# Row attention in float32: projections on row halves and attention computed turned on four column strips, in place of full-width matmuls and transposes

## The chip, the cores and the metric

The kernel runs on one core of a Trainium2 chip. The metric is the device time of one execution in microseconds; the runs of the kernel before took 3831.87 us in the median of three (3828.67 to 3832.68). A profile of one further execution is what the rows below are read from.

## The reference

The whole computation is a small two-layer tower on 64 sequences of 256 tokens with 64 channels: n-gram embeddings, row attention, a causal attention with dense experts, a state-space layer, and a sparse mixture of experts. The change is inside the row attention alone. `s` and `t` run over the 64 sequences, `l` over the 256 positions; attention is over sequences, with one set of weights for all positions (the logits are summed over `l` and `c`).

```python
mn = layernorm(m) * gamma + beta                        # m: (64, 256, 64)
v = (mn @ Wv).reshape(N, L, H, C)                       # 8 heads of 32
g = sigmoid(mn @ Wg + bg).reshape(N, L, H, C)
att = softmax(einsum('slhc,tlhc->sth', q, k) * scale, axis=1)
o = einsum('sth,tlhc->slhc', att, v) * g
h = h + o.reshape(N, L, H * C) @ Wo + bo
```

All of it is float32.

## The kernel before

`build` runs the stages one after another, each in its own block with a barrier behind it: `embed_and_logits` gathers the embeddings into H, keeps the normalized rows turned in YT and sums the logits; `row_softmax` makes MIX; `row_attention_out` (L362) computes values, gates, attention and the output projection, and adds them to H and stores H to `h1` in DRAM; then come `causal_attention`, `dense_experts`, `mamba` and `sparse_experts`.

H holds 128 tiles of 128 rows; a tile is two positions of all 64 sequences. YT holds 64 *pairs*: for pair i, partitions 0 to 63 are the 64 channels of one tile and 64 to 127 those of the other, and the 128 columns are the rows of the tiles. MIX is, for each of the 8 heads, a 128 x 128 matrix with the 64 x 64 attention weights twice on its diagonal, so that one matmul mixes both positions of a tile.

For a pair `row_attention_out` before does:

- `project` (L475): four matmuls of 256 columns, all over 128 partitions. The weight `wvg` has the values' and gates' columns for tile j in its own 64 partitions and zeros in the other 64. GpSimd has copied the pair from YT to `yt` (L406).
- ScalarE copies the values out of PSUM (L414); VectorE adds the bias to the gates (L445), ScalarE takes their sigmoid (L418).
- `attend` (L483): per head one matmul, MIX as the weight and the values of both tiles (64 columns) as data.
- VectorE multiplies by the gates (L450).
- `turn` (L489): four transposes on TensorE, and ScalarE's copy out of PSUM (L422).
- `out_rows` (L499): four matmuls of 64 columns with the turned result as the weight and `wo` as data, summed in twos.
- once for two pairs, VectorE adds the bias and H (L455, L458), and the sync engine issues two stores (L396).

The order on TensorE is written out by hand: a loop over 31 turns does attend and the next project for each of two pairs, then both turns, then both out_rows. Every engine has its own program; `kit.hold` (L99) is a semaphore wait followed by an increment of a semaphore that nobody waits for. The barrier behind the stage is in `Kit.clear` (L70), which also clears its semaphores.

Two other places of the kernel already use forms that the changed stage takes up. The causal attention multiplies on four column strips of TensorE (L818: weights of 32 columns, `tile_position=(0, 32 * h)`, 128 columns of data) and on two row halves (L799 and L800: 64 partitions each, 256 columns of data). The dense experts multiply on two row halves with 512 columns (L1251 and L1252).

Of the kernel before, what the change touches and what calls it, by code (L numbers as in the profile page):

```python
# [40 lines left out]
class Kit:  # L41
# [11 lines left out]
    def sb(self, ctx, name, shape, dt=F32):  # L53
        return ctx.enter_context(self.nc.sbuf_tensor(name, shape, dt))
# [44 lines left out]
    def hold(self, eng, sem, value):  # L99

        eng.wait_ge(sem, value)
        eng.sem_inc(self.held, 1)
# [257 lines left out]


def row_attention_out(nc, kit, a, H, YT, MIX, h1):  # L362
    N = TILES // 2
    with ExitStack() as c:
        sb = lambda n, s, d=F32: kit.sb(c, n, s, d)
        sem = lambda n: kit.sem(c, n)
        ident = sb("ident3", [P, P])
        wvg = sb("wvg", [P, 2, 512])
        wo = sb("wo", [P, 2, D])
        bg = sb("bg", [P, 256])  # L370
        bo = sb("bo", [P, D])
        yt = sb("yt3", [P, 2, P])
        v = sb("v", [P, 2, 2, 256])
        gz = sb("gz", [P, 2, 2, 256])
        og = sb("og", [P, 2, 2, 256])
        ogt = sb("ogt", [P, 2, 2, 2, P])
        res = sb("res3", [P, 4, D])
# [4 lines left out]
        w_in, yt_ready, vg_done, v_out, gz_out, sig = (sem(n) for n in ("w_in3", "yt_ready3", "vg_done", "v_out", "gz_out", "sig"))  # L382
        o_done, og_out, t_done, ogt_out, h_done, h_out, stored = (sem(n) for n in ("o_done", "og_out", "t_done3", "ogt_out", "h_done", "h_out", "stored3"))
        block = kit.block(c)

        @block.sync
        def _(sp):
            for dst, src in ((ident[:], a["ident"]), (wvg[:], a["attn_wvg"]), (wo[:], a["attn_wo"]),
                             (bg[:], a["attn_bg"].to_broadcast([P, 256])), (bo[:], a["attn_bo"].to_broadcast([P, D]))):
                sp.dma_start(dst, src).then_inc(w_in, 16)  # L390
            with sp.Fori(0, N // 2) as i:

                kit.hold(sp, h_out, i * 2 + 2)

                for l2 in range(2):
                    sp.dma_start(h1.rearrange("s (lp l2) d -> l2 s lp d", l2=2)[l2][:, bass.ds(i * 4, 4), :],  # L396
                                 H[64 * l2:64 * l2 + 64, bass.ds(i * 4, 4), :]).then_inc(stored, 16)
            sp.wait_ge(stored, 16 * N)

        @block.gpsimd  # L400
        def _(pool):
            with pool.Fori(0, N // 2) as i:
                for b in range(2):

                    kit.hold(pool, vg_done, i * 2 + b + 1)
                    pool.tensor_copy(yt[:, b, :], YT[:, bass.ds(i * 2 + b, 1), :].rearrange("p a t -> p (a t)")).then_inc(yt_ready, 1)  # L406

        @block.scalar  # L410
        def _(act):
            def values(i, b):
                kit.hold(act, vg_done, i * 2 + b + 3)
                act.activation(v[:, b], ps_vg[:, b, 0], ACT.Copy).then_inc(v_out, 1)  # L414

            def gates(i, b):
                kit.hold(act, gz_out, i * 2 + b + 1)
                act.activation(gz[:, b], gz[:, b], ACT.Sigmoid).then_inc(sig, 1)  # L418

            def turned(i, b):  # L420
                kit.hold(act, t_done, i * 2 + b + 1)
                act.activation(ogt[:, b].rearrange("p l k t -> p (l k t)"), ps_t[:].rearrange("p l k t -> p (l k t)"), ACT.Copy).then_inc(ogt_out, 1)  # L422

            values(0, 0)
            gates(0, 0)
            values(0, 1)
            with act.Fori(0, N // 2 - 1) as i:
                gates(i, 1)
                values(i + 1, 0)
                gates(i + 1, 0)  # L430
                values(i + 1, 1)
                turned(i, 0)
                turned(i, 1)
            gates(N // 2 - 1, 1)
            turned(N // 2 - 1, 0)
            turned(N // 2 - 1, 1)

        @block.vector
        def _(dve):
            dve.sem_inc(vg_done, 2)  # L440
            dve.wait_ge(w_in, 80)

            def gates(i, b):
                kit.hold(dve, vg_done, i * 2 + b + 3)
                dve.tensor_tensor(gz[:, b], ps_vg[:, b, 1], bg[:].unsqueeze(1).to_broadcast([P, 2, 256]), ALU.add).then_inc(gz_out, 1)  # L445

            def gated(i, b):
                kit.hold(dve, sig, i * 2 + b + 1)
                kit.hold(dve, o_done, i * 2 + b + 1)
                dve.tensor_tensor(og[:, b].rearrange("p l (h c) -> p h l c", h=8), ps_o[:, b], gz[:, b].rearrange("p l (h c) -> p h l c", h=8), ALU.mult).then_inc(og_out, 1)  # L450
                dve.drain()

            def residual(i):
                kit.hold(dve, h_done, i * 2 + 2)
                dve.tensor_tensor(res[:], ps_h[:], bo[:].unsqueeze(1).to_broadcast([P, 4, D]), ALU.add)  # L455
                dve.drain()
                hh = H[:, bass.ds(i * 4, 4), :]
                dve.tensor_tensor(hh, hh, res[:], ALU.add).then_inc(h_out, 2)  # L458

            gates(0, 0)  # L460
            gates(0, 1)
            with dve.Fori(0, N // 2 - 1) as i:
                for b in range(2):
                    gated(i, b)
                    gates(i + 1, b)
                residual(i)
            gated(N // 2 - 1, 0)
            gated(N // 2 - 1, 1)
            residual(N // 2 - 1)

        @block.tensor
        def _(pe):
            pe.wait_ge(w_in, 80)

            def project(i, b):  # L475
                kit.hold(pe, yt_ready, i * 2 + b + 1)
                for j in range(2):
                    for k in range(2):

                        mm = pe.matmul(ps_vg[:, b, k, j, :], yt[:, b, :], wvg[:, j, 256 * k:256 * k + 256], start=True, stop=True)  # L480
                mm.then_inc(vg_done, 1)

            def attend(i, b):  # L483
                kit.hold(pe, v_out, i * 2 + b + 1)
                for h in range(8):
                    mm = pe.matmul(ps_o[:, b, h], MIX[:, h, :], v[:, b, :, 32 * h:32 * h + 32], start=True, stop=True)
                mm.then_inc(o_done, 1)

            def turn(i, b):  # L489
                kit.hold(pe, og_out, i * 2 + b + 1)  # L490
                if b == 1:

                    kit.hold(pe, ogt_out, i * 2 + 1)
                for l in range(2):
                    for k in range(2):
                        mm = pe.transpose(ps_t[:, l, k, :], og[:, b, l, 128 * k:128 * k + 128], ident[:])
                mm.then_inc(t_done, 1)

            def out_rows(i, b):  # L499
                kit.hold(pe, ogt_out, i * 2 + b + 1)  # L500
                for l in range(2):
                    for k in range(2):
                        mm = pe.matmul(ps_h[:, 2 * b + l, :], ogt[:, b, l, k, :], wo[:, k, :], start=(k == 0), stop=(k == 1))
                mm.then_inc(h_done, 1)

            project(0, 0)
            project(0, 1)
            with pe.Fori(0, N // 2 - 1) as i:
                for b in range(2):
                    attend(i, b)  # L510

                    kit.hold(pe, gz_out, i * 2 + b + 1)
                    project(i + 1, b)
                turn(i, 0)
                turn(i, 1)
                out_rows(i, 0)
                out_rows(i, 1)
            last = N // 2 - 1
            attend(last, 0)
            attend(last, 1)  # L520
            turn(last, 0)
            turn(last, 1)
            out_rows(last, 0)
            out_rows(last, 1)

# [1965 lines left out]
```

## Time and profile before

| | |
|---|---|
| median of 3 runs | 3831.87 us (3828.67 to 3832.68) |
| profiled execution, its own time | 3828.29 us |
| span of its profile | 3826.5 us |
| TensorE busy (share of the span) | 2544.0 us (66%) |
| VectorE busy | 2059.1 us (54%) |
| GpSimd busy | 1787.9 us (47%) |
| ScalarE busy | 1304.6 us (34%) |
| mean granted TensorE clock | 0.775 of full speed |

The span begins with the first instruction and ends with the last; the execution's own time has 1.8 us more around it. The kernel is a chain of stages with barriers between them, so the shares over the whole span mix stages with different bounds, and a stage is read in its own window. A matmul in float32 leaves two records on TensorE (a transpose one), each with a load of its weights (PEld) ahead of it. The records are pipelined: a record's duration is its latency, and what one costs in a stream is the distance from its start to the next start. In the order of time, equal neighbours are merged into one row with their count.

### The profile page before, as it was taken

The page shows a single profiled execution, that of the slowest core. Times are in us where ns is not written, and L with a number is a line of the kernel's source. Part 1 is how long each engine was busy: PE and PEld are TensorE (multiplying, and loading weights), DVE is VectorE, ACT ScalarE, POOL GpSimd, SP SyncE. Part 2 cuts the span into 40 slices and gives each one's busy share as a digit, 9 for nine tenths or more (in the row PEclk, how much of TensorE's full clock was granted, in tenths as well). Part 3 has the DMA queues.
Part 4 walks back from the last instruction along what each step waited for, and adds up shares of the span by engine and source line. Part 5 has one row for each costly group of instructions (what it writes and reads, how often), then busy time and mean ns, then how long its engine had stood idle before and what let it go on. Part 6 is the DMA issues. An engine that isn't in the chain of part 4 may idle for free. (4 is left out here: it accounts for less than half of the span.)

```text
span 3826.5 us, 67415 instructions
## 1 busy us (share of the span) xinstructions
PE 2544.0 (66%) x17436; PEld 1645.3 (43%) x17436; DVE 2059.1 (54%) x4833; ACT 1304.6 (34%) x2512; POOL 1787.9 (47%) x1767
## 2 busy tenths in 40 slices
PE   2555559996888886999999963444313433189980
PEld 1333338886666662333333321222112323088880
DVE  2222223332788884666666647788775887211114
ACT  0111113322566662444444444555532111022220
POOL 6777730000333332333333225665551677577772
PEclk9777779998899998999999986666655555565565
DMA  1111110000100003000000001111210000154444
GB/s 28 24 25 24 25 22 11 11 12 19 31 12 0 0 1 127 0 0 0 0 0 0 0 15 75 68 66 57 87 55 24 22 26 25 42 133 125 129 120 133
DMA packets 195656, 150.69 MB, mean 39 GB/s; under 512 B 123383, under 2 KB 167701, under 8 KB 190451
## 3 DMA queue, kind: packets, MB, share of 16 engines
q1 hardware_dynamic: 118364, 91.32, 8.1%
q0 software_dynamic: 30720, 29.62, 3.3%
q10 hardware_dynamic: 46487, 28.82, 2.6%
q8 instruction: 28, 0.46, 0.1%
q14 instruction: 57, 0.47, 0.0%
HBM read 105.09 MB, written 46.73 MB: 40 GB/s over the span
## 5 line engine op out<-in xcount | busy, mean ns | idle before, releaser
L168 POOL DMA_INDIRECT gath<-in_emb,rows_now x384 | 396.3, 1032 | 128.5 <-issue 128.5
L2279 POOL DMA_INDIRECT ys_dram<-y,to x320 | 314.6, 983 | 128.9 <-issue 84.2
L1015 POOL TENSOR_TENSOR hid<-up,wide 126x512 f32<-126x512 f32 (+1 forms) x96 | 121.4, 1265 | 476.5 <-PE ps_d L1288 451.6
L1191 ACT ACTIVATE gate<-ps_g 128x512 f32<-128x512 f32 (+2 forms) x352 | 210.0, 597 | 373.4 <-PE ps_u L1260 284.1
L1945 POOL DMA_INDIRECT xs_dram<-rows,slot_now x256 | 265.5, 1037 | 114.5 <-issue 113.3
L1260 PE MATMUL ps_u<-xw,w 64*128 64x512 f32 x512 | 279.7, 637 | 0.0
L1259 PE MATMUL ps_g<-flt,w 64*128 64x512 f32 x512 | 279.4, 636 | 0.1
L1124 DVE TENSOR_TENSOR hid<-ps_u,gate 128x512 f32<-128x512 f32 x256 | 173.3, 687 | 161.0 <-ACT gate L1191 131.7
L2260 DVE CAST to<-x 128x4 uint32<-128x4 f32 x80 | 14.7, 184 | 327.8 <-DMA ys_dram<-y,to 324.8
L406 POOL COPY yt<-YT 128x128 f32 x64 | 18.5, 289 | 367.3 <-PE ps_vg L480 328.4
L293 PE MATMUL ps_t<-ident,ys 128*128 128x128 f32 x64 | 17.4, 428 | 234.2 <-DVE ys L244 234.2
L1288 PE MATMUL ps_d<-hid,w 128*64 128x512 f32 x512 | 171.9, 618 | 0.0
L248 DVE COPY qk<-ps_qk 128x512 f32<-128x512 f32 x64 | 44.3, 692 | 230.4 <-PE ps_qk L278 230.4
L651 POOL TENSOR_TENSOR rs<-var,half 128x4 f32<-128x4 f32 x64 | 65.1, 1018 | 186.6 <-DVE var L721 185.5
L2302 PE MATMUL ps_h<-xt,w 65*128 65x128 f32 x640 | 140.3, 391 | 16.6 <-DMA w<-in_moe_w 14.3
L1778 PE MATMUL ps_z<-w_out,V 128*128 128x64 f32 x256 | 56.4, 421 | 140.7 <-DVE V L1742 140.7
L1494 POOL TENSOR_TENSOR r<-r,Cb 128x2048 f32<-128x2048 f32 x16 | 83.5, 5218 | 141.2 <-ACT r L1578 141.2
L2311 PEld LDWEIGHTS ps_y<-w,h 128*128 128x128 f32 x640 | 137.8, 298 | 12.0
L2302 PEld LDWEIGHTS ps_h<-xt,w 65*128 65x128 f32 x640 | 127.3, 295 | 30.7 <-issue 29.0
L2129 PE MATMUL ps_x<-ident,rows 128*64 128x128 f32 x128 | 30.2, 417 | 161.8 <-DVE rows L2015 161.8
L480 PE MATMUL ps_vg<-wvg,yt 128*128 128x256 f32 x512 | 131.1, 402 | 7.1 <-DMA bo<-in_attn_bo 7.1
L2295 PE MATMUL ps_x<-ident,x 128*64 128x128 f32 x320 | 75.7, 385 | 90.1 <-DMA x<-xs_dram 90.0
(399 smaller groups left out, 7481.0 us busy)
## 6 DMA issues: line engine op xcount, KB each, us to landing
Bb<-bc_dram SPq DMA_DIRECT2D x16, 1024.0 KB, 4.7
Cb<-bc_dram SPq DMA_DIRECT2D x16, 1024.0 KB, 6.5
w<-in_moe_w ACTq DMA_DIRECT2D x160, 96.0 KB
w<-in_moe_w SPq DMA_DIRECT2D x160, 96.0 KB
xs_dram<-pad SPq DMA_DIRECT2D x8, 1320.0 KB, 15.2
x<-xs_dram SPq DMA_DIRECT2D x80, 132.0 KB, 2.5
bc_dram<-bc ACTq DMA_DIRECT2D x32, 256.0 KB, 2.0
got<-ys_dram SPq DMA_DIRECT2D x16, 512.0 KB, 5.2
```

The source lines that it names most:

```text
L168: pool.indirect_dma_start(gath[:, b, n, t, :], None, a[f"emb{n + 2}"], bass.IndirectOffsetOnAxis(ap=rows_now[:, b, n, t:t + 1], axis=0), b ...
L480: mm = pe.matmul(ps_vg[:, b, k, j, :], yt[:, b, :], wvg[:, j, 256 * k:256 * k + 256], start=True, stop=True)
L1015: pool.tensor_tensor(hid[r, j], up[r, j], wide_s[r, j], ALU.mult).then_inc(s["hid_p"], 1)
L1124: dve.tensor_tensor(up[r, j] if j < MIXED else hid[r, j % SL], ps_u[r, j % 3], gate[r, j % 4], ALU.mult).then_inc(s["upped"], 1)
L1191: act.activation(gate[r, j % 4], ps_g[r, (j + b) % 2], ACT.Silu).then_inc(s["gated"], 1)
L1259: pe.matmul(g, w13[one, e, :], flt[one, b], start=True, stop=True)
L1260: mm = pe.matmul(u, w13[other, e, :], xw[other, k], start=True, stop=True)
L1288: mm = pe.matmul(ps_d[q], w, hid[r, j % SL], start=(k == 0), stop=(j >= LAST - 1), **skip)
L1945: pool.indirect_dma_start(xs, bass.IndirectOffsetOnAxis(ap=slot_now[:, q, j, t:t + 1], axis=0), rows[:, q, j, t, :], None).then_inc(s["sca ...
L2279: pool.indirect_dma_start(ys.rearrange("p t d -> (p t) d"), bass.IndirectOffsetOnAxis(ap=to[:, b, t:t + 1], axis=0), y[:, b, t, :], None, ...
L2302: mm = pe.matmul(ps_h[:, b % 2, P * t:P * t + P], w[0:D + 1, b, t, 0:HID], xt[:, b % 2, P * t:P * t + P], start=True, stop=True)
L2311: mm = pe.matmul(ps_y[:, b % 2, D * t:D * t + D], h[:, b % 2, P * t:P * t + P], w[:, b, t, HID:HID + D], start=False, stop=True, **skip)
```

## The change

The stage works on groups of four pairs (`R = 4`, 16 groups).

- **Projections on row halves.** The weight is now `w`, with the values' and gates' 512 columns in both halves of the partitions and no zeros. Each projection is two matmuls over 64 partitions, one on the upper and one on the lower half of the rows, into two banks. A group has four: `v0` and `v1` (values of two pairs each, 256 columns of data) and `g0` and `g1` (gates of 128 channels each for all four pairs, 512 columns of data). The gates come out turned, channels on partitions, so that the bias is one number per partition and goes into ScalarE's sigmoid. VectorE's addition of the bias is gone.
- **Attention turned.** The values are now the weight (32 columns, one head) and MIX is the data (128 columns); four heads go to four column strips. A pair takes 16 matmuls in place of 8. The result has channels on partitions, which is what out_rows needs as its weight.
- **No transposes**, and no copies of them.
- The order on TensorE: for each of the four steps of a group, attend of pair i, one projection of the next group, out_rows of pair i - 1. VectorE takes the residual of a group once for its eight tiles, in the middle of the next group; the sync engine's two stores per group have eight tiles each (32 stores in place of 64). GpSimd copies four pairs at once. The loads ahead of the stage are six in place of five.

```diff
-        wvg = sb("wvg", [P, 2, 512])
+        w = sb("w3_", [P, 512])
-        bg = sb("bg", [P, 256])
+        bg = sb("bg", [P, 2])
-        ps_vg = kit.ps(c, "ps_vg", [P, 2, 2, 2, 256])
-        ps_o = kit.ps(c, "ps_o", [P, 2, 8, 2, 32])
-        ps_t = kit.ps(c, "ps_t3", [P, 2, 2, P])
-        ps_h = kit.ps(c, "ps_h", [P, 4, D])
+        ps_p = [[kit.ps(c, f"ps_p3{x}{j}", [P, 512]) for j in range(2)] for x in range(2)]
+        ps_o = [kit.ps(c, f"ps_o3{b}", [P, 2, 2, P]) for b in range(2)]
+        ps_h = [kit.ps(c, f"ps_h3{b}", [P, 2 * R, D]) for b in range(2)]
...
+        def groups(eng, step):
+
+            for g in range(-1, 1):
+                step(g, g % 2)
+            with eng.Fori(0, (GROUPS - 2) // 2) as n:
+                for b in range(2):
+                    step(n * 2 + 1 + b, (1 + b) % 2)
+            step(GROUPS - 1, (GROUPS - 1) % 2)
+
+        def there(g, n):
+            return not isinstance(g, int) or 0 <= g + n < GROUPS
...
+        @block.gpsimd
+            def step(g, b):
+                if there(g, 1):
+
+                    hold(pool, proj, (g - 1) * 4 + 4)
+                    pool.tensor_copy(yt[:, (b + 1) % 2], YT[:, bass.ds(g * R + R, R), :]).then_inc(yt_ready, 1)
...
+        @block.scalar
+            def step(g, b):
+                if there(g, 1):
+                    n, x = g + 1, (b + 1) % 2
+                    for k, what in enumerate(("v0", "g0", "g1", "v1")):
+                        hold(act, proj, n * 4 + k + 1)
+                        half = int(what[1])
+                        if k == 0:
+
+                            hold(act, og_out, n * R - R)
+                        for j in range(2):
+                            ps = ps_p[k % 2][j]
+                            if what[0] == "v":
+                                done = act.activation(v[:, x, 2 * half:2 * half + 2, j, :], ps[:].rearrange("p (i c) -> p i c", i=2), ACT.Copy)
+                            else:
+                                done = act.activation(sig[:, x, half, j], ps[:].rearrange("p (i t) -> p i t", i=R), ACT.Sigmoid, bias=bg[:, half:half + 1])
+                        done.then_inc(proj_out, 1)
...
+        @block.vector
+            def residual(g, b):
+                hold(dve, h_done, g * R + R)
+                dve.tensor_tensor(res[:, b], ps_h[b][:], bo[:].unsqueeze(1).to_broadcast([P, 2 * R, D]), ALU.add)
+                dve.drain()
+                hh = H[:, bass.ds(g * 2 * R, 2 * R), :]
+                dve.tensor_tensor(hh, hh, res[:, b], ALU.add).then_inc(h_out, 1)
+
+            def step(g, b):
+                if there(g, 0):
+                    for i in range(R):
+                        hold(dve, proj_out, g * 4 + 3)
+                        hold(dve, o_done, g * R + i + 1)
+                        hold(dve, h_done, g * R + i - 1)
+                        dve.tensor_tensor(og[:, i % 2], ps_o[i % 2][:], sig[:, b, :, :, i, :], ALU.mult).then_inc(og_out, 1)
+                        if i == 1 and there(g, -1):
+                            residual(g - 1, (b + 1) % 2)
...
+        @block.tensor
+            def project(n, x, k, what):
+
+                hold(pe, yt_ready, n + 1)
+                hold(pe, proj_out, n * 4 + k - 1)
+                half = int(what[1])
+                if what[0] == "g":
+                    for j in range(2):
+                        mm = pe.matmul(ps_p[k % 2][j][:].rearrange("p (i t) -> p i t", i=R), w[side[j], 256 + P * half:256 + P * half + P], yt[side[j], x], start=True, stop=True)
+                else:
+                    for i in range(2):
+                        for j in range(2):
+                            mm = pe.matmul(ps_p[k % 2][j][:, 256 * i:256 * i + 256], yt[side[j], x, 2 * half + i], w[side[j], 0:256], start=True, stop=True)
+                mm.then_inc(proj, 1)
+
+            def attend(g, b, i):
+                hold(pe, proj_out, g * 4 + (1 if i < 2 else 4))
+                hold(pe, og_out, g * R + i - 1)
+                for half in range(2):
+                    for j in range(2):
+                        for q in range(4):
+                            h = 4 * half + q
+                            mm = pe.matmul(ps_o[i % 2][32 * q:32 * q + 32, half, j, :], v[:, b, i, j, 32 * h:32 * h + 32], MIX[:, h, :],
+                                           start=True, stop=True, tile_position=(0, 32 * q), **skip)
+                mm.then_inc(o_done, 1)
+
+            def out_rows(g, b, i):
+                hold(pe, og_out, g * R + i + 1)
+                if i == 0:
+                    hold(pe, h_out, g - 1)
                 for j in range(2):
+                    for half in range(2):
+                        mm = pe.matmul(ps_h[b][:, 2 * i + j, :], og[:, i % 2, half, j, :], wo[:, half, :], start=(half == 0), stop=(half == 1), **skip)
                 mm.then_inc(h_done, 1)
...
+            def step(g, b):
+                for i, what in enumerate(("v0", "g0", "g1", "v1")):
+                    if there(g, 0):
+                        attend(g, b, i)
+                    if there(g, 1):
+                        project(g + 1, (b + 1) % 2, i, what)
+                    if there(g, 0) and i > 0:
+                        out_rows(g, b, i - 1)
+                    if i == 0 and there(g, -1):
+                        out_rows(g - 1, (b + 1) % 2, R - 1)
```

## Rows read from the trace of the kernel before

**Rows 1.** Order of time at the stage's ends: start us, us, engine, line, operation.

```profile
568.77 5.39 PE L480 MATMUL ps_vg<-wvg,yt 128*128 128x256 f32 x16 [7.07 <-DMA bo<-in_attn_bo]
...
574.00 1.90 PE L486 MATMUL ps_o<-v,MIX 128*128 128x64 f32 x16
...
933.56 0.42 DVE L458 TENSOR_TENSOR H_rows<-H_rows,res 128x256 f32<-128x256 f32 x1
938.24 0.10 POOL L642 MEMSET half<- 128x4 f32 x1 [27.20 <-POOLq L73]
```

**Rows 2.** Busy time in windows: length, then each engine's, clock, DMA share, GB/s.

```profile
700.00:800.00 100.00, 91.47 (x642) 84.28 (x640) 31.86 (x53) 30.85 (x54) 5.20 (x18) 0.98 0.05 10
1000.00:1300.00 300.00, 264.76 (x4043) 205.90 (x4044) 257.72 (x607) 183.69 (x605) 115.63 (x202) 1.00 0.04 9
```

**Rows 3.** Order of time on TensorE, one turn of the stage's loop.

```profile
701.99 1.90 PE L486 MATMUL ps_o<-v,MIX 128*128 128x64 f32 x16
703.72 1.95 PE L480 MATMUL ps_vg<-wvg,yt 128*128 128x256 f32 x8
705.50 0.60 PE L496 MATMUL ps_t<-ident,og 128*128 128x128 f32 x4
707.02 0.63 PE L496 MATMUL ps_t<-ident,og 128*128 128x128 f32 x4 [0.92 <-ACT ogt L422]
707.48 2.11 PE L503 MATMUL ps_h<-wo,ogt 128*128 128x64 f32 x16
709.43 1.95 PE L486 MATMUL ps_o<-v,MIX 128*128 128x64 f32 x16
...
713.00 0.44 PE L486 MATMUL ps_o<-v,MIX 128*128 128x64 f32 x3
```

**Rows 4.** Order of time on TensorE in the causal attention.

```profile
1201.54 1.09 PE L791 MATMUL ps_t<-ident,E 128*128 128x128 f32 x8
1202.56 0.48 PE L799 MATMUL ps_a<-ht,wa 64*128 64x256 f32 x1
1202.57 0.48 PE L800 MATMUL ps_b<-ht,wa 64*128 64x256 f32 x1
1202.88 0.38 PE L799 MATMUL ps_a<-ht,wa 64*128 64x256 f32 x1
...
1203.10 0.38 PE L801 MATMUL ps_a<-ht,wb 64*128 64x256 f32 x1
...
1203.31 0.38 PE L801 MATMUL ps_a<-ht,wb 64*128 64x256 f32 x1
...
1203.62 0.66 PE L791 MATMUL ps_t<-ident,E 128*128 128x128 f32 x4
1205.12 0.42 PE L818 MATMUL ps_t<-ET,v 128*32 128x128 f32 x8 [0.84 <-DVE ET L688]
...
1206.21 0.43 PE L818 MATMUL ps_t<-ET,ones 128*32 128x128 f32 x8
1206.57 0.66 PE L844 MATMUL ps_b<-wo,yt 128*128 128x64 f32 x4
```

**Rows 5.** Order of time on TensorE in the dense experts.

```profile
1600.17 0.69 PE L1251 MATMUL ps_g<-flt,w13r 64*126 64x512 f32 x1
...
1600.71 0.59 PE L1251 MATMUL ps_g<-flt,w13r 64*126 64x512 f32 x1
...
1601.23 0.39 PE L1271 MATMUL ps_w<-wtt,spread 24*128 24x512 bf16 x1
```

**Rows 6.** Groups by line in 568 to 936 us: busy, mean ns, idle before.

```profile
L450 DVE TENSOR_TENSOR og<-ps_o,gz 128x512 f32<-128x512 f32 x64 | 44.3, 692 | 62.6 <-PE ps_o L486 62.6
L418 ACT ACTIVATE gz<-gz 128x512 f32<-128x512 f32 x64 | 40.1, 626 | 7.5 <-DVE gz L445 7.5
...
L406 POOL COPY yt<-YT 128x128 f32 x62 | 17.9, 289 | 328.4 <-PE ps_vg L480 328.4
...
L418 ACT ACT_TABLE_LOAD x1 | 1.3, 1283 | 0.2 <-DVE gz L445 0.2
```

More of the change, by code:

```diff
@@ L362, in row_attention_out @@
 def row_attention_out(nc, kit, a, H, YT, MIX, h1):
-    N = TILES // 2
+    N, R = TILES // 2, 4
+    GROUPS = N // R
     with ExitStack() as c:
@@ L378, in row_attention_out @@
-        ps_vg = kit.ps(c, "ps_vg", [P, 2, 2, 2, 256])
-        ps_o = kit.ps(c, "ps_o", [P, 2, 8, 2, 32])
-        ps_t = kit.ps(c, "ps_t3", [P, 2, 2, P])
-        ps_h = kit.ps(c, "ps_h", [P, 4, D])
-        w_in, yt_ready, vg_done, v_out, gz_out, sig = (sem(n) for n in ("w_in3", "yt_ready3", "vg_done", "v_out", "gz_out", "sig"))
-        o_done, og_out, t_done, ogt_out, h_done, h_out, stored = (sem(n) for n in ("o_done", "og_out", "t_done3", "ogt_out", "h_done", "h_out", "stored3"))
-        block = kit.block(c)
+        yt = sb("yt3", [P, 2, R, P])
@@ new lines, in row_attention_out @@
+        v = sb("v", [P, 2, R, 2, 256])
+        sig = sb("sig3", [P, 2, 2, 2, R, P])
+        og = sb("og", [P, 2, 2, 2, P])
+        res = sb("res3", [P, 2, 2 * R, D])
+        ps_p = [[kit.ps(c, f"ps_p3{x}{j}", [P, 512]) for j in range(2)] for x in range(2)]
+        ps_o = [kit.ps(c, f"ps_o3{b}", [P, 2, 2, P]) for b in range(2)]
+        ps_h = [kit.ps(c, f"ps_h3{b}", [P, 2 * R, D]) for b in range(2)]
+        w_in, yt_ready, proj, proj_out, o_done, og_out, h_done, h_out, stored = (
+            sem(n) for n in ("w_in3", "yt_ready3", "proj3", "proj_out3", "o_done", "og_out", "h_done", "h_out", "stored3"))
@@ new lines, in row_attention_out, with hold @@
+        block = kit.block(c)
+        side = (slice(0, D), slice(D, P))
+        def hold(eng, handle, value):
+            if not isinstance(value, int) or value > 0:
+                kit.hold(eng, handle, value)
+        def groups(eng, step):
[5 more added lines that the diff above has]
+            step(GROUPS - 1, (GROUPS - 1) % 2)
@@ L386, in _ @@
+        def there(g, n):
+            return not isinstance(g, int) or 0 <= g + n < GROUPS
         @block.sync
         def _(sp):
-            for dst, src in ((ident[:], a["ident"]), (wvg[:], a["attn_wvg"]), (wo[:], a["attn_wo"]),
-                             (bg[:], a["attn_bg"].to_broadcast([P, 256])), (bo[:], a["attn_bo"].to_broadcast([P, D]))):
+            for dst, src in ((w[0:D], a["attn_wvg"][0:D, 0, :]), (w[D:P], a["attn_wvg"][D:P, 1, :]), (wo[:], a["attn_wo"]),
+                             (bg[:, 0:1], a["attn_bg"][:, 0:P].rearrange("o (p q) -> (o p) q", q=1)),
+                             (bg[:, 1:2], a["attn_bg"][:, P:2 * P].rearrange("o (p q) -> (o p) q", q=1)), (bo[:], a["attn_bo"].to_broadcast([P, D]))):
@@ L390, in _ @@
                 sp.dma_start(dst, src).then_inc(w_in, 16)
-            with sp.Fori(0, N // 2) as i:
-                kit.hold(sp, h_out, i * 2 + 2)
+            with sp.Fori(0, GROUPS) as g:
+                kit.hold(sp, h_out, g + 1)
                 for l2 in range(2):
-                    sp.dma_start(h1.rearrange("s (lp l2) d -> l2 s lp d", l2=2)[l2][:, bass.ds(i * 4, 4), :],
-                                 H[64 * l2:64 * l2 + 64, bass.ds(i * 4, 4), :]).then_inc(stored, 16)
-            sp.wait_ge(stored, 16 * N)
+                    sp.dma_start(h1.rearrange("s (lp l2) d -> l2 s lp d", l2=2)[l2][:, bass.ds(g * 2 * R, 2 * R), :],
+                                 H[64 * l2:64 * l2 + 64, bass.ds(g * 2 * R, 2 * R), :]).then_inc(stored, 16)
@@ L400, in _ @@
+            sp.wait_ge(stored, 16 * 2 * GROUPS)
         @block.gpsimd
         def _(pool):
[L402 to L406, printed above, removed]
+            def step(g, b):
+                if there(g, 1):
+                    hold(pool, proj, (g - 1) * 4 + 4)
+                    pool.tensor_copy(yt[:, (b + 1) % 2], YT[:, bass.ds(g * R + R, R), :]).then_inc(yt_ready, 1)
@@ L410, in _ @@
+            groups(pool, step)
         @block.scalar
         def _(act):
[L412 to L436, printed above, removed]
+            act.wait_ge(w_in, 96)
+            def step(g, b):
[13 more added lines that the diff above has]
+                        done.then_inc(proj_out, 1)
@@ L438, in _ @@
+            groups(act, step)
         @block.vector
         def _(dve):
[L440 to L450, printed above, removed]
-                dve.drain()
@@ L453, in residual @@
[L453 to L466, printed above, removed]
@@ L467, in _ @@
-            gated(N // 2 - 1, 0)
-            gated(N // 2 - 1, 1)
-            residual(N // 2 - 1)
+            dve.wait_ge(w_in, 96)
+            def residual(g, b):
+                hold(dve, h_done, g * R + R)
+                dve.tensor_tensor(res[:, b], ps_h[b][:], bo[:].unsqueeze(1).to_broadcast([P, 2 * R, D]), ALU.add)
+                dve.drain()
+                hh = H[:, bass.ds(g * 2 * R, 2 * R), :]
[9 more added lines that the diff above has]
+                            residual(g - 1, (b + 1) % 2)
@@ L471, in _ @@
+            groups(dve, step)
+            residual(GROUPS - 1, (GROUPS - 1) % 2)
         @block.tensor
         def _(pe):
-            pe.wait_ge(w_in, 80)
-            def project(i, b):
-                kit.hold(pe, yt_ready, i * 2 + b + 1)
-                for j in range(2):
[L478 to L503, printed above, removed]
-                mm.then_inc(h_done, 1)
@@ L506, in _ @@
[L506 to L521, printed above, removed]
@@ L522, in _ @@
-            turn(last, 1)
-            out_rows(last, 0)
-            out_rows(last, 1)
+            pe.wait_ge(w_in, 96)
+            skip = dict(skip_group_check=True)
+            def project(n, x, k, what):
[10 more added lines that the diff above has]
+                mm.then_inc(proj, 1)
@@ L528 @@
+            groups(pe, step)
+            out_rows(GROUPS - 1, (GROUPS - 1) % 2, R - 1)
 NEG = -1e30
```

7 lines of the change are left out of this document (removed).

## The prediction

> **What bounds the kernel now.** I read the page's windows first, then the groups by line inside the stage, then the order of time. The stage to be rewritten runs from the first projection at 568.77 us to the last addition into H, which ends at 933.56 + 0.42 = 933.98 us: 365.2 us of the 3826.5 us span [rows 1]. In it TensorE is busy 91.47 of every 100 us at a granted clock of 0.98 (of the full 2.4 GHz), while VectorE has 31.86, ScalarE 30.85 and GpSimd 5.20 [rows 2]. So TensorE's own stream is the bound, and the length of the stage is that of its list of instructions plus its few waits.
>
> One turn of the loop handles two pairs of tiles, and the stream shows its parts back to back [rows 3]. From one second attend to the next (701.99 to 713.00) it takes 11.01 us: attend 1.73 us (to 703.72), project 1.78 us (to 705.50), the two turns 705.50 to 707.48 = 1.98 us with 0.92 us of waiting for ScalarE's copy inside, out_rows 707.48 to 709.43 = 1.95 us, and the next attend and project, 709.43 to 713.00, 3.57 us. That adds to 11.01. Per record (a float32 matmul leaves two): attend is 16 records in 1.73 us = 0.108 us each (64 columns); project is 8 in 1.78 = 0.222 us (256 columns); out_rows is 16 in 1.95 = 0.122 us (64 columns). That a 64-column record costs 0.11 to 0.12 us, more than a quarter of the 256-column one (0.056), says that short matmuls pay for loading 128 columns of weights and not for their data.
>
> **The change, part by part.** I count one *phase* of the new stream: attend of one pair, one of the four projections of the next group, out_rows of the pair before. A group is four pairs, so there are 16 groups and 64 phases; the old stream took 11.01 / 2 = 5.51 us per pair.
>
> *Attend.* 16 matmuls = 32 records, each with a weight tile of 32 columns and 128 columns of data, in turn on four column strips. The causal attention further on has exactly this form, 128*32 with 128 columns in float32: the first 8 records start at 1205.12, the sixth 8 at 1206.21, which is 1.09 / 5 = 0.218 us per 8 records, that is four strips at once [rows 4]. So 4 x 0.218 = 0.87 us against 1.73.
>
> *Project.* The old one multiplied a weight half full of zeros over 128 rows. The new one uses 64 rows twice. The causal attention's L799 and L800 show such a pair: starts at 1202.56 and 1202.57, in the same time, and a steady step of 1203.31 - 1203.10 = 0.21 us (1203.10 - 1202.88 = 0.22) for two records of 256 columns [rows 4]. A v projection is 4 such steps = 0.87 us. A g projection has 512 columns, 2 steps: L1251 shows 1600.71 - 1600.17 = 0.54 us for the first and 1601.23 - 1600.71 = 0.52 us for the second, change of form included [rows 5]; the 512 columns themselves are twice 0.217 = 0.43 us, so 0.86 us and 0.1 us of change on each side. Four projections serve four pairs, so it is 0.87 us per phase against 1.78.
>
> *Turns.* Gone: 0.99 us per pair with its wait. *out_rows* is the same: 8 records at 0.122 = 0.98 us.
>
> *Changes of form*, three per phase, which the old stream had none of. Strips to full width: 1206.21 + 0.218 = 1206.43, the next starts at 1206.57: 0.14 us; the first step on row halves is 0.32 us for 0.22: 0.10 more. I take 0.24 us for strips to halves. Halves to full: 1203.31 + 0.21 to 1203.62: 0.10 us. Full to halves in that stage: 1201.54 + 8 x 0.107 = 1202.40, next 1202.56: 0.16 us [rows 4]; 0.107 is half of 0.21, a 128-column record beside a 256-column one. Full to strips is not shown without a wait before it; its bounds are 0 and 0.26 us (the 0.16 and the long first step of 0.10), and I take the nearest clean row, 0.16 us. Together 0.50 us per phase, between 0 and, if each cost 0.27, 0.81.
>
> The Trainium skill ("TensorEngine Tiling (Array Packing)", Key Properties) says that a change of tiling mode drains TensorE. The gaps of 0.10 to 0.16 us above agree in kind. Its drain, if it were the whole 0.166 us that its page "TensorE: Matmul & The Clock Gate" (Single matmul latency) gives as the constant of a fast matmul, with my 0.10 us of exposed weight load, would make 0.8 us per phase and, over 60 phases, about 18 us more than my sum.
>
> *Sum of a phase*: 0.87 + 0.24 + 0.87 + 0.10 + 0.98 + 0.16 = 3.22 us against 5.51.
>
> *Waits.* out_rows of a pair needs VectorE's multiplication (0.69 us [rows 6]) and comes two projections, an out_rows and an attend (over 3 us) after the attend that feeds it. ScalarE's eight evictions of 512 columns per group, at most 0.63 us each [rows 6], are 5.0 us in a group of 12.9 us, and each projection bank is wanted again two phases on. VectorE: four multiplications, and a residual of two operations at 512 columns, which I take at 0.69 us each like the old 512-column ones: 4.2 us of 12.9. GpSimd copies 512 columns, at most 4 x 0.289 = 1.16 us [rows 6], with a whole group of time. What hides all of it is the order of the stream, which stays one phase or more ahead; if the residual sat in front of a multiplication at a bad moment it would still be inside the 3 us. SP issues 32 stores of twice the size in place of 64; only the last is exposed.
>
> *Start.* One load more to issue, about 0.5 us (bound: 0 to 1). Then four projections with nothing beside them. They begin slowly: the first 16 records of the stage took 5.2 us (568.77 to the attend at 574.00) where 16 x 0.222 = 3.6 [rows 1]. I take v0 and g0 at half speed, 2.0 us each; v1 must wait until g0 is out, behind ScalarE's two evictions of v0 (1.2), a table load (1.3 [rows 6]) and two sigmoids (1.25): from 569.3 that is 575.3, and v1 ends at 576.3.
>
> *Middle and end.* 15 groups with a projection: 60 x 3.22 = 193.2, to 769.5. The last group without: 4 x (0.87 + 0.14 + 0.98 + 0.16) = 8.6, to 778.1. One more out_rows 1.0, then the residual 0.3 + 0.69 + 0.1 + 0.69 = 1.8: 780.9. The old stage ended at 933.98. Gain 153.1 us, less 0.5 for the larger last store: 152.6. On the profiled execution's own 3828.29 us that makes 3675.7 us; the median of the runs is 3.6 us higher, 3831.87, so I forecast 3831.87 - 152.6 = **3679 us**. Nothing else in the kernel is touched, and the next stage starts after a barrier (GpSimd's first memset at 938.24, 4.3 us after the last addition [rows 1]), so a gain here should pass to the end whole.
>
> **The rivals.**
>
> *R1, the forecast*: strips and halves run together, changes of form cost as shown. 3679 us (own range 3660 to 3700, from +-0.3 us per phase). Chance 0.70.
>
> *R2, the stream is broken more than the causal stage shows*: three changes of form per 3 us, and five semaphore waits per phase where the old stream had eleven in 11 us, so that TensorE's queue no longer runs ahead and each part starts late. With 0.6 to 0.8 us more per phase the stage is 36 to 48 us longer: 3715 to 3727 us. For it: TensorE stands idle for 0.84 us before L818. Against: that one is a wait for VectorE's data, and the causal stage has a change about every 1 us and loses only the 0.1 to 0.16 us named. Chance 0.17.
>
> *R3, the changes of form are free* where no data is waited for, or the short attend lets weight loads of out_rows hide: 60 x 0.50 = 30 us less: 3649 us. Chance 0.08.
>
> *R4, slower: the tiles do not run at once.* If the 32 records of attend followed one another at 0.107 us for 128 columns, attend would take 3.42 us; and the halves of a projection one after another 1.73 us. Phase: 3.42 + 1.73 + 0.98 + 0.5 = 6.63 us, 60 x (6.63 - 3.22) = 205 us and, for the attends of the last group, 10 us more: 3894 us. With the projections at once, attend alone decides: without it a phase is 2.35 us, so the change loses from 5.51 - 2.35 = 3.16 us on, 0.099 us per record, where the trace shows 0.027. The same side would come out with the clock at half; but it stood at 1.00 in the causal stage with both forms and 88% busy [rows 2]. Chance 0.03, the clock included.
>
> *R5, that it does nothing*, since TensorE is not the bound: the windows exclude it; VectorE's 31.86 of 100 us cannot hold 365 us. What remains, 0.02, is for outcomes between R2 and the old time.
>
> **How the numbers follow.** The range has to reach R2 and R3 and leaves R4 and R5 out: 3648 to 3730 us; the low end is all changes of form free, the high end 0.8 us more per phase. About 0.2% (8 us) either way is what a measurement of this kernel can tell from no change. Faster by more: R1 to R3 and half of R5, 0.96; within: 0.01; slower: 0.03.
>
> **What would show it.** In the profile after: a period of about 12.9 us per group; the 32 records of attend starting over 0.8 to 0.9 us, eight to 0.22 us; pairs of projection records with the same start; no turn; TensorE with no wait over 0.3 us in the loop; ScalarE near 40% busy; a stage of some 212 us. I am wrong if attend's records start more than 0.05 us apart, if a gap of more than 0.3 us stands at a change of form (R2), if the granted clock falls below 0.9 in the loop, or if a wait for ScalarE or VectorE returns each phase.

## The result and the profile after

The changed kernel takes 3674.05 us in the median of four runs (3672.15 to 3675.35), the kernel before 3830.27 us in the four beside it: a ratio of 0.9595, 95% interval 0.9581 to 0.9609. The forecast was 3679 us, range 3648 to 3730. The profiled execution took 3674.67 us with a span of 3672.9 us.

The stage in the order of time, its ends and one phase (start us, us, engine, line), which answer to [rows 1] and [rows 3]:

```profile
569.74 2.08 PE L494 MATMUL ps_p<-w_,yt 64*128 64x256 f32 x8 [8.46 <-DMA bo<-in_attn_bo]
...
577.41 1.08 PE L504 MATMUL ps_o<-MIX,v 128*32 128x128 f32 x32
...
682.03 1.08 PE L504 MATMUL ps_o<-MIX,v 128*32 128x128 f32 x32
683.04 1.13 PE L490 MATMUL ps_p<-yt,w_ 64*128 64x512 f32 x4
684.10 1.10 PE L514 MATMUL ps_h<-wo,og 128*128 128x64 f32 x8
685.13 1.08 PE L504 MATMUL ps_o<-MIX,v 128*32 128x128 f32 x32
686.14 1.14 PE L494 MATMUL ps_p<-w_,yt 64*128 64x256 f32 x8
687.21 1.10 PE L514 MATMUL ps_h<-wo,og 128*128 128x64 f32 x8
688.24 1.08 PE L504 MATMUL ps_o<-MIX,v 128*32 128x128 f32 x32
...
764.87 1.08 PE L504 MATMUL ps_o<-MIX,v 128*32 128x128 f32 x32
...
766.91 1.08 PE L504 MATMUL ps_o<-MIX,v 128*32 128x128 f32 x32
...
773.16 0.69 DVE L463 TENSOR_TENSOR H_rows<-H_rows,res 128x512 f32<-128x512 f32 x1
778.41 0.10 POOL L647 MEMSET half<- 128x4 f32 x1 [40.52 <-POOLq L73]
```

A phase, attend to attend, is 685.13 - 682.03 = 3.10 us (3.11 the next), where a pair took 5.51 us: 1.01 us from the start of attend to the projection, 1.06 or 1.07 us for the projection, 1.03 us for out_rows. No row carries a wait. The stage runs from 569.74 to 773.85 us = 204.1 us, for 365.2 before. The windows, with the columns of [rows 2], show TensorE without a gap and the clock at its upper level, 2.4 GHz:

```profile
600.00:700.00 100.00, 100.00 (x1479) 73.17 (x1476) 32.61 (x49) 37.79 (x65) 4.87 (x9) 1.00 0.10 21
700.00:770.00 70.00, 70.00 (x1080) 52.28 (x1079) 23.62 (x35) 24.46 (x42) 2.42 (x4) 1.00 0.09 19
```

So the stage gained 161.1 us, the span only 153.6. The 7.5 us between them lie outside the stage: its first projection starts 1.0 us later, the barrier comes 0.3 us later after its last addition (4.56 us for 4.26), and the stages behind it are about 6 us longer. One of those is the causal attention. Here is the last addition of each of its 64 steps, in the kernel before and after (count: min/median/max ns, first to last start):

```profile
L709 DVE TENSOR_TENSOR X<-X,ps_b x64: 286/289/290, 992.4 to 1450.8; 128x128 f32 x56, 128x128 f32<-128x128 f32 x8
```

```profile
L714 DVE TENSOR_TENSOR X<-X,ps_b x64: 286/286/289, 832.2 to 1294.3; 128x128 f32 x56, 128x128 f32<-128x128 f32 x8
```

458.4 us became 462.1, in a stage that the diff does not touch.

The old stage holds something that I had read only as a mean. Its loop did not take 11.01 us in all turns: 28 of them did, within 0.1 us, and three took about 14.3 us. Here is a usual turn and a slow one of the kernel before (columns of [rows 2]):

```profile
684.43:695.45 11.02, 10.07 (x73) 9.29 (x73) 3.59 (x6) 3.43 (x6) 0.58 (x2) 0.98 0.06 12
695.45:709.74 14.29, 13.34 (x75) 12.10 (x75) 3.62 (x6) 3.43 (x6) 0.58 (x2) 0.77 0.04 9
```

The clock fell from 2.4 to 1.2 GHz for part of that turn, while TensorE stood waiting for 0.95 us of every 11. These three turns cost some 10 us of the 365.2. The new stage has none.

### The profile page after: what moved, and what is told of

Same layout as the page of the kernel before. It is cut to its first block and busy times, and to the rows that moved or that the text cites. A ratio compares the mean times of both kernels' runs of the same rounds, so it can differ in the third digit from the quotient of the medians.

```text
span 3672.9 us, 67588 instructions
## 1 busy us (share of the span) xinstructions
PE 2435.5 (66%) x18068; PEld 1504.3 (41%) x18076; DVE 2013.5 (55%) x4737; ACT 1270.0 (35%) x2448; POOL 1778.4 (48%) x1719
## 5 line engine op out<-in xcount | busy, mean ns | idle before, releaser
L2267 DVE COPY y<-ps_y 128x256 f32<-128x256 f32 x80 | 34.0, 424 | 255.5 <-PE ps_y L2316 254.9
L2307 PE MATMUL ps_h<-xt,w 65*128 65x128 f32 x640 | 147.9, 407 | 12.0 <-DMA w<-in_moe_w 10.0
L2316 PEld LDWEIGHTS ps_y<-w,h 128*128 128x128 f32 x640 | 146.1, 314 | 12.9
L2316 PE MATMUL ps_y<-w,h 128*128 128x64 f32 x640 | 135.7, 388 | 0.0
L286 PEld LDWEIGHTS ps_att<-qk 64*64 64x64 f32 x2048 | 108.5, 134 | 36.8 <-issue 36.8
```

The costliest lines, as they stand in the source:

```text
L286: mm = pe.matmul(ps_att[r, p, :], qk[r, p % 2, 0, 64 * s:64 * s + 64], qk[r, p % 2, 1, 64 * s:64 * s + 64], start=False, stop=False, skip_ ...
L2307: mm = pe.matmul(ps_h[:, b % 2, P * t:P * t + P], w[0:D + 1, b, t, 0:HID], xt[:, b % 2, P * t:P * t + P], start=True, stop=True)
L2316: mm = pe.matmul(ps_y[:, b % 2, D * t:D * t + D], h[:, b % 2, P * t:P * t + P], w[:, b, t, HID:HID + D], start=False, stop=True, **skip)
```

## The experiments

**e1 and e2: both kernels again**, unchanged, each once with a profile.

> The kernel before, unchanged, to see how much the stages that the change does not touch move from one profile to the next. In the two profiles at hand the row attention became 161.1 us shorter (first projection to last addition, 365.2 to 204.1), but the span only 153.6: some 1 us went before the first projection and at the stage's end, and about 6 us were lost later (causal attention +3.7, dense experts +5.5, state-space layer -3.9). Theory 'noise': this run's causal loop (first to last L709) and dense experts differ from the first profile's 458.4 us and from its 790.96 us (L1251 first to L1815 first) by as much, 2 to 6 us. Rival 'given back': they agree with the first profile within 1 us, and only the changed kernel has the longer ones.

> The changed kernel once more, for the same question. Noise: the causal loop is anywhere between 458 and 462 us. Given back: it is 462 again, within 1 us. The row attention itself has a fixed stream: both theories expect 204 us within 1.

The kernel before took 3827.78 us and the changed one 3673.29 us. The causal loop:

```profile
L709 DVE TENSOR_TENSOR X<-X,ps_b x64: 286/289/290, 990.8 to 1449.2; 128x128 f32 x56, 128x128 f32<-128x128 f32 x8
```

```profile
L714 DVE TENSOR_TENSOR X<-X,ps_b x64: 286/286/290, 834.2 to 1296.4; 128x128 f32 x56, 128x128 f32<-128x128 f32 x8
```

458.4 and 462.2 us: the 3.7 us are given back each time, not noise. The dense experts (from the first L1251 to the first L1815) took 791.0 and 790.9 us in the two profiles of before and 796.5 and 792.9 after: there a part is noise. The slow turns were two in this profile of before, three in the first. The changed stage took 205.4 us here (570.5 to 775.9), 1.3 more than in the first profile and so just outside what both theories allowed; that of before took 362.5. So in this pair the stage gained 157.0 us and the span 154.5 (3826.0 to 3671.5): 2.5 us are lost outside the stage and not 7.5, though the causal loop's 3.7 are there again. What the other stages add or give back differs from profile to profile.

**e3: attend's matmuls strip by strip.**

```diff
-                for half in range(2):
-                    for j in range(2):
-                        for q in range(4):
+                for q in range(4):
+                    for half in range(2):
+                        for j in range(2):
```

> The changed kernel with the 16 matmuls of attend in another order: four matmuls on one strip, then four on the next, in place of four strips in turn. Same work, same instructions. Theory (strips overlap only where neighbours in the stream are on different strips, since the records start in order): attend costs up to 32 x 0.107 = 3.4 us less what overlaps at the three seams, so about 2.6 to 3.4 us in place of 0.87, the phase 4.9 to 5.6 us in place of 3.11, and the kernel 105 to 160 us above the changed one, near the kernel before. Rival (TensorE's queue finds the free strip by itself): attend stays at 0.87 and the time is unchanged within 0.2%.

3758.58 us, ratio to before 0.9823 (0.9807 to 0.9840). In the order of time on TensorE:

```profile
684.81 2.46 PE L504 MATMUL ps_o<-MIX,v 128*32 128x128 f32 x32
687.21 1.13 PE L494 MATMUL ps_p<-w_,yt 64*128 64x256 f32 x8
688.27 1.10 PE L514 MATMUL ps_h<-wo,og 128*128 128x64 f32 x8
689.30 2.46 PE L504 MATMUL ps_o<-MIX,v 128*32 128x128 f32 x32
```

Attend takes 2.40 us for 1.01 with the same instructions, the phase 4.49 us. The order makes the difference, so TensorE's queue does not make up for it by itself. My size was too high all the same: the kernel is 85 us above the changed one beside it, where 105 to 160 were expected, and attend without the change of form takes 2.26 us, 0.071 us per record, where one strip alone should give 0.107 by the estimate. More overlaps than the three seams; how, these rows do not show.

**e4: projections at full width again.**

```diff
-        w = sb("w3_", [P, 512])
+        w = sb("w3_", [P, 2, 512])
...
-                        mm = pe.matmul(ps_p[k % 2][j][:].rearrange("p (i t) -> p i t", i=R), w[side[j], 256 + P * half:256 + P * half + P], yt[side[j], x], start=True, stop=True)
+                        mm = pe.matmul(ps_p[k % 2][j][:].rearrange("p (i t) -> p i t", i=R), w[:, j, 256 + P * half:256 + P * half + P], yt[:, x], start=True, stop=True)
...
-                            mm = pe.matmul(ps_p[k % 2][j][:, 256 * i:256 * i + 256], yt[side[j], x, 2 * half + i], w[side[j], 0:256], start=True, stop=True)
+                            mm = pe.matmul(ps_p[k % 2][j][:, 256 * i:256 * i + 256], yt[:, x, 2 * half + i], w[:, j, 0:256], start=True, stop=True)
```

> The changed kernel with the row halves undone alone: the projections are again over 128 partitions with the weight half full of zeros, four strips and the missing transposes stay. By the terms of the sum: the projection takes 8 x 0.222 = 1.78 us in place of 0.87, and the two changes of form to and from halves (0.10 before it, 0.10 after it) become none, leaving the one from strips to full width: phase 3.11 + 0.91 - 0.20 = 3.8 us, so 60 x 0.7 + 4 more in the start = 46 us above the changed kernel, 3720 us. Rival (the halves bring nothing but the shorter list of waits): within 10 us of the changed kernel.

The weights' loads change with it. 3715.77 us, ratio to before 0.9713 (0.9697 to 0.9729), 42 us above the changed kernel beside it. The phase:

```profile
680.85 1.08 PE L504 MATMUL ps_o<-MIX,v 128*32 128x128 f32 x32
681.86 2.00 PE L494 MATMUL ps_p<-w_,yt 128*128 128x256 f32 x8
683.69 1.00 PE L514 MATMUL ps_h<-wo,og 128*128 128x64 f32 x8
684.62 1.08 PE L504 MATMUL ps_o<-MIX,v 128*32 128x128 f32 x32
```

3.77 us, for 3.8 forecast: the projection 1.83 us in place of 1.07, out_rows 0.93 in place of 1.03, as one change of form ahead of it is gone.

**e5: the row halves alone, in the kernel before.**

```diff
-                for j in range(2):
-                    for k in range(2):
-
-                        mm = pe.matmul(ps_vg[:, b, k, j, :], yt[:, b, :], wvg[:, j, 256 * k:256 * k + 256], start=True, stop=True)
+                for k in range(2):
+                    for j in range(2):
+                        r = slice(D * j, D * j + D)
+                        mm = pe.matmul(ps_vg[:, b, j, k, :], yt[r, b, :], wvg[r, 256 * k:256 * k + 256], start=True, stop=True)
...
-                kit.hold(dve, vg_done, i * 2 + b + 3)
+                kit.hold(dve, v_out, i * 2 + b + 1)
```

> The kernel before with the row halves alone: project is four matmuls over 64 partitions in turn on the two halves, each half with its own bank, and VectorE's addition of the bias waits for ScalarE's copy of the same banks; attend, turns and out_rows as before. By the terms of the sum: 4 steps of 0.217 = 0.87 us, 0.16 + 0.10 on the way in, 0.10 on the way out = 1.23 us for 1.78, so 0.55 us per pair and 64 x 0.55 = 35 us below the kernel before. Rival (the halves pay only with the other parts, since here VectorE and ScalarE now follow one another and TensorE waits for them): within 8 us of the kernel before.

3815.54 us in the median of ten runs, which spread from 3795.21 to 3850.68; ratio 0.9977 (0.9954 to 1.0000). A usual turn of the loop fell from 11.01 to 9.87 us, 0.57 us per pair where 0.55 was expected. But in the profiled execution (3813.53 us) four turns in a row took 17.35, 17.35, 17.34 and 15.53 us. Two of them:

```profile
762.12:779.47 17.35, 16.48 (x74) 14.23 (x74) 3.61 (x6) 3.53 (x6) 0.58 (x2) 0.50 0.04 8
779.47:796.82 17.35, 16.48 (x74) 14.23 (x74) 3.61 (x7) 3.53 (x6) 0.58 (x2) 0.50 0.04 8
```

The clock stood at 1.2 GHz through them. That costs 28 us, where the slow turns of the kernel before cost 6 to 10, and over half of the 35 us gained in the stream is gone. The other nine runs have no profile; that their spread comes from more or fewer such turns is likely and not shown. The total alone, 10 us below the kernel before, would have spoken for the rival, and wrongly.

**e8: only the waits, in the kernel before.**

```diff
                     attend(i, b)
+                    if b == 1:
+                        turn(i, 0)

                     kit.hold(pe, gz_out, i * 2 + b + 1)
                     project(i + 1, b)
-                turn(i, 0)
                 turn(i, 1)
...
-                values(i + 1, 1)
                 turned(i, 0)
+                values(i + 1, 1)
                 turned(i, 1)
```

> The kernel before with its list of TensorE put in another order and nothing else: the first turn stands ahead of the second project, the second turn behind it, so that ScalarE's copy between them is covered by the project (ScalarE's copy of the first turn goes ahead of its copy of the values). It prices the waits alone. By the trace of before TensorE waits 0.92 us in each turn of the loop, and three of the 31 turns take 14.26 us in place of 11.01 with the clock granted at 0.77 in them. Theory A (the waits are worth their length, and without them the slow turns vanish too): a turn of 10.1 us, 31 x 0.92 = 29 us and 7 to 10 us of slow turns, 36 to 39 us below the kernel before. Theory B (the slow turns have nothing to do with the waits): 29 us below, with slow turns left in the profile. Rival (the project merely moves the wait to out_rows): within 8 us of the kernel before.

3789.91 us, ratio 0.9891 (0.9875 to 0.9908): 41 us below the kernel before. All 30 turns between the residuals of the loop take 9.90 or 9.91 us, and the clock holds (columns of [rows 2]):

```profile
600.00:700.00 100.00, 99.19 (x731) 93.48 (x730) 36.29 (x61) 34.81 (x61) 5.80 (x20) 1.00 0.06 13
```

31 x 1.11 = 34 us of shorter turns, somewhat more than the bare waits (29 us) since their restarts go too, and 6 to 10 us of slow turns. Theory A, and an edit of the order that gives over a quarter of the change's gain by itself.

**e9: halves and waits together**, the edits of e5 and e8.

> The row halves alone together with the turns in the new order. With the turns where they were, the halves shortened a turn of the loop by 1.13 us (11.01 to 9.88), 35 us in all, but the kernel by only 10: in its profile four turns ran at a granted clock of 0.50 to 0.60 and took 15.5 to 17.35 us. Theory (TensorE's waits, now a larger part of each turn, let the clock fall; without waits it holds): a turn of 9.0 us, no slow turn, and 35 us below the kernel with the turns moved. Rival (row halves themselves bring the clock down): slow turns stay, and the gain over the kernel with the turns moved stays near 10 us.

3754.07 us, ratio 0.9797 (0.9781 to 0.9814), 36 us below e8 in the same comparison. Every turn takes 8.82 us, none is slow, the clock is 1.00 from 580 to 840 us. Where TensorE hardly waits, the halves pay in full: 9.91 - 8.82 = 1.09 us per turn, 0.54 per pair.

**e6: form changes halved, in the changed kernel.**

```diff
-                for i, what in enumerate(("v0", "g0", "g1", "v1")):
-                    if there(g, 0):
-                        attend(g, b, i)
-                    if there(g, 1):
-                        project(g + 1, (b + 1) % 2, i, what)
-                    if there(g, 0) and i > 0:
-                        out_rows(g, b, i - 1)
-                    if i == 0 and there(g, -1):
-                        out_rows(g - 1, (b + 1) % 2, R - 1)
+                for i in (0, 2):
+                    if there(g, 0):
+                        attend(g, b, i)
+                        attend(g, b, i + 1)
+                    if there(g, 1):
+                        for k in (i, i + 1):
+                            project(g + 1, (b + 1) % 2, k, ("v0", "g0", "g1", "v1")[k])
+                    if i == 0 and there(g, -1):
+                        out_rows(g - 1, (b + 1) % 2, R - 2)
+                        out_rows(g - 1, (b + 1) % 2, R - 1)
+                    if i == 2 and there(g, 0):
+                        out_rows(g, b, 0)
+                        out_rows(g, b, 1)
```

with `og` of R buffers, and VectorE's wait on `h_done` a whole group back.

> The changed kernel with the parts of two phases put together: attend of two pairs, two projections, out_rows of two pairs, so three changes of form in two phases in place of six; the gated result has four buffers so that nothing new is waited for. Theory (a change of form costs what the changed trace shows, 0.14 + 0.10 + 0.10 + 0.05 = 0.39 us per phase): 0.195 us less per phase, 60 x 0.195 = 12 us below the changed kernel, ratio to it 0.9968. Rival (the 0.39 us are the pipeline's latency at each new set of banks and waits, not at the form): no gain, within 3 us.

3651.41 us, ratio to before 0.9544 (0.9531 to 0.9557), the fastest of all; its interval lies below the changed kernel's. Two phases:

```profile
684.97 1.96 PE L504 MATMUL ps_o<-MIX,v 128*32 128x128 f32 x64
686.85 1.13 PE L490 MATMUL ps_p<-yt,w_ 64*128 64x512 f32 x4
687.82 1.03 PE L494 MATMUL ps_p<-w_,yt 64*128 64x256 f32 x8
688.77 2.00 PE L514 MATMUL ps_h<-wo,og 128*128 128x64 f32 x16
690.70 1.96 PE L504 MATMUL ps_o<-MIX,v 128*32 128x128 f32 x64
```

5.73 us for two, 2.87 per phase: 0.24 us less, where 0.195 was expected. That is 15 us in the stage; some 4.5 us more came from the causal loop, which took 457.6 us here.

The gain also prices the changes of form better than the expectation did. Half of them are gone, and 0.24 us per phase with them, so all three together cost 0.48 us per phase and not 0.39. Two lone parts less one doubled part give each: attend 2 x 1.01 - 1.88 = 0.14 us, the projection 1.06 + 1.07 - 1.92 = 0.21 us, out_rows 2 x 1.03 - 1.93 = 0.13 us. What the second part adds is the part itself: 1.88 - 1.01 = 0.87 us for attend, 0.86 for the projection, and 1.93 - 1.03 = 0.90 for out_rows, not 0.98. The rival falls: the two attends put together still write different banks and still have their own semaphore waits, and the second costs 0.87 us with nothing on top.

**e7: the causal loop moved by 16 instructions.**

```diff
+            for _ in range(16):
+                act.sem_inc(kit.held, 1)
             act.wait_ge(s["zeroed"], 2)
```

and the same on SyncE, VectorE and TensorE.

> The changed kernel with 16 more one-word instructions (increments of a semaphore that nobody waits for) on each of four engines ahead of the causal attention's loop; nothing else. It asks why that loop takes 462.1 us behind every form of the new stage and 458.4 us behind the old one, 29.89 against 29.63 us per turn of four steps, the same in each repetition. Theory (where the loop's instructions lie in memory decides it): the loop's turn is another number, 29.6 to 30.2 us, not 29.89. Rival (something the new stage leaves behind, or the state in which the engines enter): 29.89 again, within 0.02.

```profile
L718 DVE TENSOR_TENSOR X<-X,ps_b x64: 286/289/290, 836.3 to 1293.0; 128x128 f32 x56, 128x128 f32<-128x128 f32 x8
```

456.7 us, 5.4 less than in the changed kernel. From one such addition to the next, the four steps of a turn take 7.22, 7.20, 7.20 and 7.92 us = 29.54 (medians), the changed kernel's 7.24, 7.21, 7.51 and 7.93 = 29.89, the old one's 7.32, 7.20, 7.20 and 7.92 = 29.64. The new row attention is the same here as in the changed kernel, so it does not by itself fix the loop's length; instructions added ahead of the loop shift it. Whether that is their place in memory or something that follows from it stays open, as does whether the old stage's 458.4 us has the same cause: one number of added instructions was tried. In the total (3668.66 us, ratio 0.9590, 0.9575 to 0.9605) the 5 us are not resolved from the changed kernel's 0.9595; only the trace shows them.

## Why the prediction came out

*What bounds.* Right, and shown: each edit of TensorE's list alone moved the time by its own length, once the clock held.

*Attend, 0.87 us on four strips.* Right: 1.01 us with the 0.14 of leaving the form, and a second attend behind the first takes 0.87 (e6). e3 shows that it is the turn-taking of the strips that makes it so.

*Projection, 0.87 us with 0.10 on each side.* Right: 1.06 and 1.07. Undoing it cost 42 us where 46 were expected (e4); adding it alone gave 0.57 and 0.54 us per pair (e5, e9).

*The changes of form.* Right: 0.50 us per phase was put down, with 0.16 for full width to strips although no row of before showed that one alone, and e6 gives 0.48. R3, all of them free, is excluded by that. The sum by a full drain at every change, which I had set beside the rule of the Trainium skill ("TensorEngine Tiling (Array Packing)", Key Properties), was 0.8 us per phase; measured are 0.48.

*out_rows, 0.98 us.* This is the mis-sized term. It takes 0.90 us (e6). The row of [rows 3] from which I took 0.122 us per record has a wait inside that no mark shows: its second eight records belong to the second turn, and ScalarE's copy of that one ends only at 707.78 + 0.60 = 708.38. From the kernel before:

```profile
707.78 0.60 ACT L422 ACTIVATE ogt<-ps_t 128x512 f32<-128x512 f32 x1 [0.90 <-PE ps_t L496]
```

```profile
708.52 1.08 PE L503 MATMUL ps_h<-wo,ogt 128*128 128x64 f32 x8
709.43 0.27 PE L486 MATMUL ps_o<-v,MIX 128*128 128x64 f32 x1
```

The first eight take 708.52 - 707.48 = 1.04 us, the second eight 0.91. So in place of 3.22 a phase takes 0.87 + 0.86 + 0.90 + 0.48 = 3.11.

*Start and end.* The stage's steps began at 577.41 us, forecast 576.3 (the start's own terms add up to 575.05 for v1 and not to the 575.3 put down; it began at 576.34). The stage ended at 773.85, forecast 780.9. Between them lie 196.4 us where 204.6 were forecast. Of the 8.2 us, 60 x 0.11 = 6.6 are the phases. Another 1.0 is a slip in the sum: it has 60 + 4 + 1 = 65 out_rows for 64 pairs, as the first phase of the first group has none. The last group's four steps take 2.04 or 2.05 us each for 2.15, 0.4 us.

*"A gain here should pass to the end whole."* This step failed. Of 161.1 us 153.6 arrived in the first pair of profiles, of 157.0 us 154.5 in the second. In both, 3.7 us went in the causal loop, which the change does not touch; e7 shows that instructions ahead of that loop can move it by as much, and no run shows that this is the cause here. The rest is 1.3 us at the stage's two ends and what differs between profiles, and stays open. Without this loss the time would have been 3668 to 3670 us. It nearly cancels the 7.0 us by which the stage ended before its forecast: that the profiled execution took 3674.67 us for a forecast of 3675.7 is luck to that extent.

*The waits.* I priced the turns at 0.99 us per pair with their wait and took the old stage as one length of 365.2 us. The sum was right, since the slow turns were in that length, but I did not see them: 31 x 11.01 is 341 us from the first attend on, and 351 were there. Part of the gain, 6 to 10 us, is the clock that no longer falls.

Put in a row on the medians of their own comparisons: waits gone, 41 us (e8); row halves, 36 us (e9); what is left, strips in place of full width, no transposes, larger groups and VectorE's shorter list, some 80 us. No run takes that last part asunder; e9's pair takes 4.41 us and the new phase 3.11, which is 1.30 x 64 = 83 us.

*The rivals.* R2's broken stream did not come: no gap stands in the loop. R4 did not, but e3 shows how near it lies: another order of the same 16 matmuls gives back 85 of the 154 us.

## What to carry to other kernels

Price short float32 matmuls by the distance between starts, and take the price of a tiled form from another stage of the same kernel that has it; then count the changes of form and lay like beside like, as e6 does. Look for a hidden wait before taking a price from a row: merged records can hide a short one, as out_rows did. Write neighbours in the stream onto different strips. Before crediting a total to an edit, list the period of every turn of the loop: this loop, with a short wait of TensorE in every turn, lost its clock for some turns, and a good edit then looked like nothing (e5), while closing the waits was worth more than their length (e8).

## What was not expected of the hardware

With TensorE waiting some 9% of each turn (10.07 us busy of 11.02), the granted clock fell in two or three of 31 turns in the kernel before, and in e5 (8.97 of 9.87) for four in a row; with 99 to 100% busy (e8, e9, the changed kernel) it never fell in the stage's loop. The Trainium skill ("TensorE: Matmul & The Clock Gate", A second HAM failure mode: psum-queue depth-cycling) tells of a bf16 kernel whose short idles between groups of matmuls let the clock swing; the traces of this stage agree in kind. Short waits do not always do it: the causal attention of the kernel before kept 1.00 with TensorE busy for 264.76 of 300 us [rows 2]. An untouched loop changed by up to 1.2% (456.7 to 462.2 us) from kernel to kernel, moved when 16 instructions per engine were put ahead of it, and repeated its value in both profiles of a kernel. Matmuls on one strip in a run took 0.071 us per record in e3, not 0.107, and why is open.
